# Masked attention with residual and norm: the extra item of a block ahead of its attention, whole-array transposes, whole copies first, another end

**Profile.** The page is one execution under the profiler, slowest core; times in us unless marked ns, Lnnn a source line. Parts: engine busy times, 40 slices in busy tenths (PEclk is TensorE's granted clock), DMA queues, the critical chain, the costliest instruction groups (busy, mean ns, idle before and its releaser), DMA issues.

```text
span 872.0 us, 15297 instructions
## 1 busy us (share of the span) xinstructions
PE 850.8 (98%) x5222; PEld 469.8 (54%) x5222; DVE 748.0 (86%) x1844; ACT 564.5 (65%) x944; POOL 771.2 (88%) x495
## 2 busy tenths in 40 slices
PE   8999999999999999999999999999999999999885
PEld 4555555555655556555565555555555555645444
DVE  4788888999889988899889998899888999899955
ACT  5766675567756687566865667756685567754562
POOL 3699989989999899998999989999999989987871
PEclk9999999999999999999999999999999999999998
DMA  6121021000311014010230102300032000300031
GB/s 198 38 96 38 13 68 54 25 13 26 128 55 37 1 60 126 22 37 1 85 122 1 37 2 85 121 25 14 1 115 68 1 13 25 121 1 2 0 98 48
DMA packets 40540, 44.10 MB, mean 51 GB/s; under 512 B 1937, under 2 KB 36369, under 8 KB 40465
## 3 DMA queue, kind: packets, MB, share of 16 engines
q1 hardware_dynamic: 39920, 42.87, 15.0%
q10 hardware_dynamic: 544, 0.26, 0.1%
HBM read 34.73 MB, written 8.39 MB: 49 GB/s over the span
## 4 chain that ended last, share of the span: by engine, by line
PE 91%; DVE 4%; ACT 3%; POOL 1%; issue 1%; DVEq 0%; POOLq 0%; ACTq 0%
PE ot_ps L403 25%; PE ps L385 21%; PE ps L452 10%; PE ps L420 10%; PE ps L391 6%; PE ps L490 6%; PE ps L464 5%; PE ps L482 3%; ACT probs L760 2%; PE ps L437 2%; DVE ps L598 2%; DVE ps L607 1%; PE ps L427 1%; PE ps L474 1%; PE ps L572 1%
## 5 line engine op out<-in xcount | busy, mean ns | idle before, releaser
L951 POOL TENSOR_TENSOR psums<-psums,probs 128x1024 f32<-128x1024 f32 x186 | 443.4, 2384 | 35.4 <-ACT probs L760 22.8
L760 ACT ACTIVATE probs<-ps 128x512 f32<-128x512 f32 x512 | 293.0, 598 | 200.7 <-DVE ps L598 192.8
L607 DVE CUSTOM_DVE_ANT_0 ps<-ps,mask_n 128x512 f32<-128x512 f32 x512 | 342.0, 716 | 62.0 <-PE ps L420 52.9
L598 DVE SCALAR_TENSOR_TENSOR ps<-mask_t,ps 128x512 f32<-128x512 uint8 x512 | 321.3, 696 | 12.4 <-PE ps L391 12.3
L403 PE MATMUL ot_ps<-probs,v_sb 128*64 128x512 f32 x1024 | 248.3, 605 | 0.0
L385 PE MATMUL ps<-staged 64*128 64x512 f32 x1536 | 231.2, 404 | 4.5 <-ACT probs L760 4.3
L385 PEld LDWEIGHTS ps<-staged 64*128 64x128 f32 x1536 | 142.2, 185 | 67.6 <-DVE mx L607 29.9
L403 PEld LDWEIGHTS ot_ps<-probs,v_sb 128*64 128x64 f32 x1024 | 62.2, 136 | 113.3 <-issue 109.5
L420 PE MATMUL ps<-staged 64*128 64x512 f32 x512 | 115.2, 459 | 4.1 <-ACT staged L790 1.5
L391 PE MATMUL ps<-mrow,sel 64*128 64x512 f32 x512 | 104.5, 394 | 0.0
L936 POOL TENSOR_TENSOR staged<-plain,staged 128x512 fp32r<-128x512 f32 x64 | 82.3, 1287 | 16.2 <-ACT plain L798 16.2
(11 more groups left out here) (93 smaller groups left out, 788.6 us busy)
## 6 DMA issues: line engine op xcount, KB each, us to landing
adj_u<-in_adj_dram SPq DMA_DIRECT2D x32, 256.0 KB, 4.4
mask_t<-in_adjt_dram SPq DMA_DIRECT2D x32, 256.0 KB, 3.2
y<-in_x_dram SPq DMA_DIRECT2D x16, 512.0 KB, 3.9
xt_sb<-in_xt_dram SPq DMA_DIRECT2D x15, 512.0 KB, 3.6
out_dram<-y SPq DMA_DIRECT2D x15, 512.0 KB, 2.9
xt_sb<-in_xt_dram SPq DMA_DIRECT2D x2, 256.0 KB, 3.6
out_dram<-y SPq DMA_DIRECT2D x2, 256.0 KB, 3.0
wv<-in_wv_dram SPq DMA_DIRECT2D x1, 256.0 KB, 6.0
```

What stands on the lines that cost most here:

```text
L598: nc.vector.scalar_tensor_tensor(out=banks[h][:], in0=mask_t[:, j, f * HALF:(f + 1) * HALF], scalar=-1.0, in1=banks[h][:], op0=ALU.add, op ...
L607: nc.vector.tensor_tensor_reduce(out=banks[h][:], in0=banks[h][:], in1=mask_n[:, i, a * HALF:(a + 1) * HALF], scale=1.0, scalar=-3.0e38, o ...
L760: nc.scalar.activation(probs[n % RING][:, h, a], banks[h][:], ACT.Exp, scale=SCALE * BIG).then_inc(S["p_ready"], 1)
L951: nc.gpsimd.tensor_tensor(out=psums[:, :, f], in0=psums[:, :, f], in1=both[:, :, a], op=ALU.add).then_inc(S["sum_done"], 1)
```

**Timings so far.**

| what | value |
|---|---|
| time, median of 3 runs | 873.33 us (873.18 to 873.39) |
| the profiled execution: its own time / its span | 873.75 / 872.0 us |
| mean granted TensorE clock | 0.997 of full speed |
| TensorE (PE) busy | 850.8 us, 98% of the span |
| GpSimd (POOL) busy | 771.2 us, 88% |
| VectorE (DVE) busy | 748.0 us, 86% |
| ScalarE (ACT) busy | 564.5 us, 65% |
| share of PE in the chain that ended last | 91% |

**Computes.**

```python
q, k, v = split_heads(x @ Wq), split_heads(x @ Wk), split_heads(x @ Wv)   # 4 heads of 64
sim = einsum('bhid,bhjd->bhij', q, k) * 64 ** -0.5
sim = where(adj[:, None], sim, -finfo.max)
attn = softmax(sim, axis=-1)
out = einsum('bhij,bhjd->bhid', attn, v)          # heads joined again
return layernorm(x + out @ Wo + bo)               # x: (8, 1024, 256) float32, adj: (8, 1024, 1024) bool
```

**Patch.** In blocks with n % 4 other than 3 the extra item goes ahead of the attention (and so ahead of the row sums "l"). The maxima, m, are transposed by one product of 128 columns in place of two of 64. For a projection, ScalarE first copies the whole product out of its bank and then rounds from that copy in SBUF, where it rounded out of the bank and then copied. The last block makes its scores ahead of the attention; in the end part one half of the last row sums goes into ot_ps, the first output tile takes its bank later, the normalisation of the first half stands behind the last masks instead of ahead of them, and GpSimd adds one bias a block later.

```diff
+        if last and pp == 1 and n == 7:
+            order += [("s", (n, 0)), ("s", (n, 1))] + attention
-        if n % 4 == 3:
+        elif n % 4 == 3:
...
-            order += [("max", (n, 0)), ("s", (n, 0)), ("s", (n, 1)), ("max", (n, 1))] + attention
+            order += [("max", (n, 0)), ("s", (n, 0)), ("s", (n, 1)), ("max", (n, 1))] + extra.get(n, []) + attention
         order += after.get(n, [])
         if n % 4 == 1:
             order.append(("l", 0 if n > 4 else 1))
-        order += extra.get(n, [])
+        if n % 4 == 3:
+            order += extra.get(n, [])
...
-                for half in COLUMNS:
-                    last = nc.tensor.matmul(bank[half, 0:P], m[:, half], ident[:], start=True, stop=True)
-                last.then_inc(S["mt_full"], 1)
+                nc.tensor.matmul(bank[:, 0:P], m[:], ident[:], start=True, stop=True).then_inc(S["mt_full"], 1)
...
-            first, = take("o", 0, B, 0)
-            banks = [take("l", 1, B, 0)[0], take("l", 1, B, 0)[0]]
+            pe.wait_ge(S["n_done"], n_half(end, 0))
+            sums_at = [ot_ps[:, 0, 0:HALF // 2], take("l", 1, B, 0)[0][:, 0:HALF // 2]]
...
                 if n == 4:
-                    pe.wait_ge(S["n_done"], n_half(end, 0))
-                    output(0, first)
+                    bank, = take("o", 0, B, 0)
+                    output(0, bank)
                     attend_tile(end, T - 1, 0)
...
                         if kind == "s":
-                            if last and pp == 1 and idx == (7, 0):
+                            mask(s, *idx, banks)
+                            if last and pp == 1 and idx == (7, 1):
                                 normalise(s, 0)
-                            mask(s, *idx, banks)
...
+            def rounded_part(s, k):
+
+                which, f = UNITS[k]
+                fs = slice(f * HALF, (f + 1) * HALF)
+                act.wait_ge(S["prj_out"], n_prj(s, k))
+                nc.scalar.copy(hi[s % 3][which][:, fs], plain[:, which, fs]).then_inc(S["hi_done"], 1)
...
                         elif kind == "prj":
-                            high_part(s + idx[1], idx[0], banks[0])
                             whole_part(s + idx[1], idx[0], banks[0])
+                            rounded_part(s + idx[1], idx[0])
...
-                        if (pp, n) == (1, 5 if last else 7):
+                        if (pp, n) == (1, 6 if last else 7):
                             add_bias(b, 0)
```

More of the change, by code:

```diff
@@ L571, in _ @@
                     for h in range(2):
-                        nc.tensor.matmul(banks[c][h * DH:(h + 1) * DH, 0:HALF // 2], ones[:], part[:, h, c * HALF // 2:(c + 1) * HALF // 2],
+                        nc.tensor.matmul(sums_at[c][h * DH:(h + 1) * DH], ones[:], part[:, h, c * HALF // 2:(c + 1) * HALF // 2],
                                          start=n == 0, stop=False)
@@ L575, in _ @@
             for c in range(2):
-                qs = slice(c * HALF // 2, (c + 1) * HALF // 2)
                 for h in range(2):
-                    last = nc.tensor.matmul(banks[c][h * DH:(h + 1) * DH, 0:HALF // 2], ones[:], parts[5][:, h, qs],
+                    last = nc.tensor.matmul(sums_at[c][h * DH:(h + 1) * DH], ones[:], parts[5][:, h, c * HALF // 2:(c + 1) * HALF // 2],
                                             start=False, stop=True)
@@ L715, in _ @@
             drive(body)
-            out_banks = [ring.take("o", 0, B, 0)[0][0]]
-            sum_banks = [ring.take("l", 1, B, 0)[0][0] for c in range(2)]
-            out_banks += [ring.take("o", c, B, 0)[0][0] for c in range(1, 4)]
+            ring.take("l", 1, B, 0)
+            out_banks = [ring.take("o", c, B, 0)[0][0] for c in range(4)]
             residual(B - 1, 0, out_banks[0])
@@ L723, in _ @@
             dve.wait_ge(S["l_full"], n_half(2 * B - 1, 1))
-            nc.vector.reciprocal(rsum[:, quarters[0]], sum_banks[0][:, 0:HALF // 2]).then_inc(S["half_done"], 1)
+            nc.vector.reciprocal(rsum[:, quarters[0]], ot_ps[:, 0, 0:HALF // 2]).then_inc(S["half_done"], 1)
             dve.wait_ge(S["half_done"], 1)
@@ L791, in high_part @@
                                      scale=1.0 if which else 1.0 / BIG).then_inc(S["hi_done"], 1)
+            def rounded_part(s, k):
[3 more added lines that the diff above has]
+                nc.scalar.copy(hi[s % 3][which][:, fs], plain[:, which, fs]).then_inc(S["hi_done"], 1)
             def whole_part(s, k, bank):
                 which, f = UNITS[k]
+                act.wait_ge(S["prj_full"], n_prj(s, k))
                 if s > 0:
@@ L881, in _ @@
             drive(body)
-            ring.take("o", 0, B, 0)
-            _, (bank, _) = [ring.take("l", 1, B, 0)[0] for c in range(2)]
             quarter = slice(HALF + HALF // 2, N)
+            (bank, _), = ring.take("l", 1, B, 0)
             act.wait_ge(S["l_full"], n_half(2 * B - 1, 1) + 1)
```

**Effect.** The edit cost 7.1% of the run time.

The kernel takes 936.26 us (median of 5, 935.72 to 936.52) where it took 873.33 us: a ratio of 1.0715, 95% interval 1.0701 to 1.073. The prediction was 920 us, range 898 to 938.

The account below looks back on a forecast made before the run. TensorE was taken to bound the kernel, busy for 850.8 of 872.0 us, so its waits are paid in full. 873.3 + 50 (items) - 1 (transposes) - 2 (end) = 920 us, range 898 to 938.

Parts of the forecast that it names:

- The bank of the first score tile is late, the item waits, and the wait cannot be made good.: Middle blocks: the item's bank is free only after ScalarE's first exponential; TensorE stands about 0.5 us, loop 6.25 to 6.75 us.
- 88 such items.: Blocks with an item that takes a bank: 72 in six middle batches, 11 in the first, 5 in the last.
- A wait of 0.57 us each, 50 us in all.: In front of each extra item, restarts and late ScalarE included: 88 x 0.57 = +50 us.
- A late attention and late row sums cost nothing further.: Behind the item: the attention needs nothing that is late; the sum held no further term for it.
- Whole copies leaving first free a projection's bank 0.6 us sooner, where nothing waits.: ScalarE's copies out of a projection's bank: bank free 0.6 us sooner, no wait there, no term in the sum.
- Transposes as one product, -1 us.: The 31 transposes of the maxima, each as one product, save perhaps 1 us in all.
- The end, -2 us.: Scores ahead of the attention: sums need not stand 1.61 us for the exponential, start some 1.9 us sooner; -2 us.
- the 3 us that I counted for the small changes: The forecast's gains outside the item's move: 1 us for the transposes and 2 us for the end.

**Why the prediction was right, and which terms it mis-sized.**

The change made the kernel 7.2% slower, 936.3 against 873.3 us, because the extra item ahead of the attention must take the PSUM bank of the first score tile before ScalarE has taken the exponential out of it. TensorE, the bound engine, stands 0.68 us on average in front of each of 88 items, 60.1 us. With the item alone put back behind the attention the kernel took 867.9 us, and of the 68.8 us between the two traces 59.4 were these waits and 6.3 a wait for the bank of the row sums. With the item alone moved in the old kernel it took 941.1 us.

- *The bank of the first score tile is late, the item waits, and the wait cannot be made good.* Right, and shown: with the item one step earlier still, between scores and second maxima, where it takes another bank, no item waited although the attention was as late. That kernel took 901.5 us, 33.6 us more than with the item behind the attention, so the order has other costs too: 13.2 us of other waits, and 20.4 us of TensorE's busy time. With half of the attention in front of the item the waits were 2.7 us and the time 881.6 us. The Trainium skill, "Perfetto Trace Analysis", section Optimization Strategy, says that the same gap repeated on the engine that should be saturated can mean too few buffers for the next tile; the trace agrees, with 88 gaps, and here the number of banks was the same before: it was the order that took the filling work away.
- *88 such items.* Right: the trace counts 88 waits.
- *A wait of 0.57 us each, 50 us in all.* The step that was mis-sized: it was 0.68 us, 60.1 us. I read the wait from one block, in which TensorE took 2.87 us from the first maxima to the end of the second. Its first score tile had to wait for the last exponential of the block before (389.03 us, the tile at 389.13), and its second for the bank of a projection. In the 20 blocks of this kind the wait after was 0.49 us on average, as I had read it. In a block without such waits TensorE takes 2.61 us, while the way over VectorE and ScalarE is 3.25 us, and 52 of the 88 items waited 0.68 to 0.84 us. A faster TensorE only waits longer. Six more waited 1.33 to 1.36 us, as a mask conversion of 1.9 us kept ScalarE from the exponentials.
- *A late attention and late row sums cost nothing further.* The prediction said that the attention needs nothing that is late, but it did not ask who needs the attention. They cost 6.3 us: in one block of a batch ScalarE's copy of the values waits for the late attention, a conversion of 1.9 us and the copy of the row sums come behind it, and the next scores wait 0.9 us for the row sums' bank. With the conversion moved behind that copy these 6.3 us vanished, but the next item waited longer and the whole was 8.7 us slower, so that block has no slack to give.
- *Whole copies leaving first free a projection's bank 0.6 us sooner, where nothing waits.* Wrong: the second score tile behind the projection waited for that bank. In the old kernel it started 0.14 to 0.15 us after the copy that freed the bank had ended, in all 36 blocks in which maxima and both score tiles come right behind a projection; with the whole copies first it started 0.34 to 0.62 us after that copy. With the item behind the attention and the old transposes, so that only the whole copies and the end were new, the kernel took 867.96 us where the one before took 874.03 us in the same rounds, 6.1 us less. The two traces are 4.9 us apart: the score tiles of these 36 blocks are 4.5 us shorter from start to start, the end is 1.3 us shorter, and the very first products of the kernel took 0.7 us longer, by no change of theirs. The same score tiles behind output tiles and behind values differ by less than 0.1 us each in sum. Such waits stand in no row of TensorE's waits: they lie inside its busy time, and only the length of a group of products shows them.
- *Transposes as one product, -1 us.* They gave nothing that shows: 867.89 us with one product, 867.96 us with two. They took 3.3 us off TensorE's busy time, and the time from the maxima behind them to the scores grew from 0.43 to 0.57 us, because those scores wait for ScalarE's last exponential of the block before. They started 0.10 us after it had ended, behind 31 of 32 transposes, with one product and with two.
- *The end, -2 us.* It gave about 1.3 us (from the last transpose to the end of the span 43.6 us, where it was 44.9 us), as the sums there now wait 0.37 us for VectorE's normalisation.

By the two traces: +59.5 for the items (60.1 - 0.6), +6.3 for the row sums' bank, -1.6 for the sums at the end no longer waiting for the exponentials, +0.4 in other waits, -3.7 of busy time make +60.9 of the +62.8 us of the spans. The remaining 1.9 us are idle time in front of the scores that stands in no row of waits (12.9 us there, of which 10.9 are in rows; 4.5 and 4.3 before): what the transposes saved and the scores then waited.

That the result lies inside the range, 2 us below its upper end, is in part luck. With the item alone moved the kernel took 941.1 us; less the 3 us that I counted for the small changes that would be 938.1 us, just outside. They gave 4.9 us (941.1 against 936.3 us).

**What to carry to other kernels.**

In a ring of buffers the place of a step decides which buffer it takes: count back by the ring's length, find who leaves that buffer last, and compare the way over the other engines with the work that the bound engine has left in between. Work that takes no buffer of the ring, such as the attention here, is the filler that hides this way. What stood behind the filler and takes such a buffer should not be moved ahead of it without that count. And read the slack from the tightest block of a loop, not from the first that comes to hand, for a faster engine waits longer.

**What the runs showed of the hardware.**

In the kernel with one mask conversion moved behind the row sums (944.99 us), seven items waited 1.67 or 1.68 us, and four of these waits were followed by a fall of TensorE's clock. What sets these four apart was not tried. In the kernel after, none of the 88 waits, 0.28 to 1.36 us long, was followed by one: from 20 to 920 us the granted clock stood at 1.00. The timeline of one of the four, and the windows there (stretch: us, TensorE busy and matmuls, granted clock, DMA share, GB/s):

```profile
466.69 0.50 PE L467 MATMUL ps<-wv_hi,x_hi 128*128 128x256 f32 x2 [1.67 <-ACT probs L761]
...
468.63 0.63 PE L467 MATMUL ps<-wv_hi,x_lo 128*128 128x256 f32 x2
469.19 2.60 PE L408 MATMUL ot_ps<-probs,v_sb 128*64 128x512 f32 x8
```

```profile
467.00:468.00 1.00, 1.00 (x8) 0.57 0.08 24
468.00:469.00 1.00, 1.00 (x6) 0.50 0.77 239
...
470.00:471.00 1.00, 1.00 (x6) 0.72 0.00 0
```

The clock is at 0.50, that is 1.2 GHz of 2.4, from about 467.1 to 470.6 us, with TensorE at work again since 466.69 us; the value products take 0.63 us a pair instead of 0.40, the attention 2.60 instead of 1.94 us. The Trainium skill, "TensorE: Matmul & The Clock Gate", section A second HAM failure mode: psum-queue depth-cycling, says of another kernel, in bf16, that small, frequent idle times between groups of matmuls that go round the PSUM banks made the clock swing. Here 88 gaps of 0.68 us on average did not do so, and four of seven gaps of 1.7 us were followed by a fall.

Changing from one kind of product to another has a price inside TensorE's busy time. With the item between the scores and the second maxima there is one more change in each of 88 blocks, and the busy time rose by 20.4 us (864.3 against 843.9 us). About 15 us of that lie at the changes: in one block 0.13 us more from scores to projection, 0.10 us more at the maxima behind it. Which property of the products makes it was not tried.
